# First layer norm of a transformer block: scaling on ScalarE instead of VectorE, its shift on GpSimd, and a two-operation form of the late queries

## Chip, cores and metric

One Trainium2 chip, one of its cores. The metric is the time of one execution on the device in microseconds; the profile adds one execution with its trace.

## The reference

The kernel computes one transformer block over 16 sequences of 256 positions and 128 features, in float32:

```
mod = (silu(c) @ wmod)                     # sa, ca, ga, sb, cb, gb of each sequence
h = layernorm(x) * (1 + ca) + sa           # first layer norm, no learned gain
x = x + ga' * attention(h)                 # 16 heads of 8, rope on Q and K, causal
h = layernorm(x) * (1 + cb) + sb
x = x + gb' * moe(h)                       # groups of 4 sequences in shape only:
                                           # top 2 of 8 experts, capacity, 2 shared experts
```

`layernorm(x)` is `(x - mean) / sqrt(var + 1e-5)` over the 128 features; `ga'` and `gb'` are the gates with a magnitude of at least 0.25. The attention is softmax(QK/sqrt(8)) V Wo.

## The kernel before

The work goes by sequence ("batch", 16 of them) in the attention and by pairs of sequences (8 of them, 512 positions) in the feed-forward part. A batch is two tiles of 128 positions by 128 features; all of x stays on the chip in `x_all`. Each engine has a queue of its own, in which it runs instructions strictly in order and waits at semaphores.

The order in each queue is written down as due times. For each engine and stage there is a time within a period (16.0 for a batch of the attention, 23.6 for a pair of the feed-forward part); stage `s` of batch `n` is due at its time plus `n` periods, and the queue is the list of all stages sorted by due time. So the stages of up to five batches are interleaved. The due times set the order alone; when a stage runs is left to the semaphores.

The stages of the attention that the change and the steps of the prediction touch, for batch `b`:

- `stats` (VectorE, L881 and L884): mean and variance of the two tiles into `mv1`. It waits for the normalised tiles of the batch before.
- `rstd` (GpSimd, L525 and L527): adds the epsilon and raises to the power -0.5, into `rstd1`.
- `norm` (VectorE, L889): `(x - mean) * rstd` into `xn1`, one instruction for each tile, two for a batch. There is one `xn1`; it waits for the transposes of the batch before.
- `x_turn` (TensorE, L1145): transposes the two tiles into `ps_a`. It stands in TensorE's queue behind `max.4` and ahead of `max.5`.
- `h1`, `h1_high` (ScalarE, L696 and L712), `h1_low` (VectorE, L952): modulation, and the split into two float32r halves for the projections.
- `qk.0`, `qk.1`, `v` (TensorE, L1163 to L1165 and L1186), `rope` (VectorE, L966), `add` (GpSimd, L606), `hi` (ScalarE, L729), `lo` (GpSimd, L612), `v_copy` (ScalarE, L722): projections, rope, split of Q and K, values. SyncE writes Q and K to device memory and loads them spread out by head; for batch 0 a part of the loads is issued by ScalarE (`get_first`, L736 and L740).
- `max.r` (TensorE, L1214 for the causal mask and L1216 for the scores), `dmax.r` (VectorE, L974), `neg` (VectorE, L981 and L983), `m_turn` (TensorE, L1227), `m_copy` (ScalarE, L747): twelve rounds of scores for the row maxima, which are then appended to the queries.
- `late_act` (ScalarE, L767) and `late_pool` (GpSimd, L572): the queries of the second half of the positions, spread out by group of heads; two groups on either engine, each a multiplication by a column of ones and zeros (`own`).
- `exp.r` (TensorE, L1250, and L1254 for the last four rounds), `aexp.r` (ScalarE, L757), `mask.u` (GpSimd, L619), `values.u` (TensorE, L1270): twelve rounds of scores, exponentials into `probs`, masks and products with the values. Round `r` of the scores uses one of two banks and waits for the exponential two rounds back.
- `o_turn`, `on_turn`, `wo` (TensorE), `onorm`, `gated` (VectorE), `x1` (GpSimd, L626): output of the attention.

The second layer norm has its scaling on ScalarE already (`norm2`, L833, four tiles for a pair of sequences), as `x * rstd + shift` with both factors from columns, and its shift from two more GpSimd operations behind the power (L638 and L640).

The lists of due times that matter here, of ScalarE and VectorE (the first two parts are prepared for batch `b`; `aexp` of the same batch comes three to four periods later):

```
    ("act", "prepare"): """
        h1 0.00, h1_high 0.95, hi 11.15, v_copy 12.93""",
...
    ("act", "weigh"): """
        aexp.0 50.95, aexp.1 51.10, aexp.2 51.66, aexp.3 52.04, aexp.4 54.74, aexp.5 55.61, aexp.6 56.66,
        aexp.7 56.78, aexp.8 60.27, aexp.9 60.53, aexp.10 60.99, aexp.11 61.83""",
...
    ("dve", "prepare"): """
        stats 0.00, norm 13.84, h1_low 17.07, rope.0 24.42, rope.1 28.58""",
```

Of the kernel before, what the change touches and what calls it, by code (L numbers as in the profile page):

```python
# [10 lines left out]
ALU = mybir.AluOpType  # L11
# [3 lines left out]
P = 128  # L15
B, S, D = 16, 256, 128
NT = S // P
# [58 lines left out]
    ("act", "prepare"): """  # L76
        h1 0.00, h1_high 0.95, hi 11.15, v_copy 12.93""",
    ("act", "reach"): """
# [6 lines left out]
    ("dve", "prepare"): """  # L85
        stats 0.00, norm 13.84, h1_low 17.07, rope.0 24.42, rope.1 28.58""",
    ("dve", "maxima"): """
# [93 lines left out]
def run(engine, stages, early=()):  # L181
    for stage, n in stages_of(engine):
        name, _, k = stage.partition(".")
        if (name, n) in early:
            continue
        if k:
            stages[name](n, int(k))
        else:
            stages[name](n)
# [17 lines left out]
def block_kernel(nc, x, wqkv, wo, gate_w, wgu, wd, c, wmod, rope, out):  # L207
# [3 lines left out]
    with ExitStack() as ctx:  # L211
        def sb(name, shape, dt=F32):
            return ctx.enter_context(nc.sbuf_tensor(name, shape, dt))
# [4 lines left out]
        def sem(name):  # L218
            return ctx.enter_context(nc.semaphore(name))
# [40 lines left out]
        ve1 = sb("ve1", [P, NT])  # L260
        rstd1 = sb("rstd1", [P, NT])
        xn1 = sb("xn1", [P, NT, D])
        h1T = sb("h1T", [P, S])
# [90 lines left out]
        w_loaded, route_consts = sem("w_loaded"), sem("route_consts")  # L354

        ln1_stats, ln1_mv, ln1_var, ln1_rstd, xn1_ready = (
            sem("ln1_stats"), sem("ln1_mv"), sem("ln1_var"), sem("ln1_rstd"), sem("xn1_ready"))
# [155 lines left out]
        def _(pool):  # L513
# [9 lines left out]
            def variance_power(b, mv, ve, rstd, ready, added, done):  # L523
                pool.wait_ge(ready, b + 1)
                g.tensor_scalar(ve[:, :], mv[:, :, 1], EPS, None, ALU.add).then_inc(added, 1)  # L525
                pool.wait_ge(added, b + 1)
                g.tensor_tensor(rstd[:, :], ve[:, :], minus_half[:, 0:ve.shape[1]], ALU.pow).then_inc(done, 1)  # L527

            def rstd_of(b):
                if b > 0:  # L530
                    pool.wait_ge(xn1_ready, NT * b)
                variance_power(b, mv1, ve1, rstd1, ln1_mv, ln1_var, ln1_rstd)

            link(g.memset(ident[:, :], 0.0))
# [30 lines left out]
            def late_by_pool(b, g2):  # L565
                pool.wait_ge(max_put, 16 * NA * (b + 1))
                pool.wait_ge(q_loaded[b % NQ], 16 * 3 * (b // NQ + 1))
                if b == 0:
                    pool.wait_ge(own_made, 1)
                if b >= NL:  # L570
                    pool.wait_ge(exp_scores, NR * (b - NL + 1))
                g.tensor_scalar(q_late[b % NL][0:KM, :, g2, :], q_all[b % NQ][0:KM, :, P:S].bitcast(F32),  # L572
                                own[0:KM, g2:g2 + 1], None, ALU.mult).then_inc(late_odd, 1)

# [99 lines left out]
        def _(act):  # L674
# [20 lines left out]
            def modulated(dst, src, b, which):  # L695
                return s.activation(dst, src, ACT.Identity, scale=mod[:, b, which:which + 1],  # L696
                                    bias=mod[:, b, which + 1:which + 2])

            def h1(b):
# [150 lines left out]
            def y_copy(i):  # L850
# [6 lines left out]
                for j in range(2):  # L857
                    y = ps_b[:, S * j:S * j + S]
                    if i == G - 1:
# [4 lines left out]

            run("act", {"norm2": norm2, "wd_high": wd_high, "hhi": hid_high, "clear_k": clear_k, "clear_v": clear_v, "load_down": load_down, "get_first": get_first, "w_load": w_load, "w_high": w_high, "h1": h1, "h1_high": h1_high, "v_copy": v_copy, "hi": hi, "m_copy": m_copy, "aexp": exp, "late_act": late_by_act, "o_copy": o_copy,
                        "on_copy": on_copy, "h2": h2, "h2hi": h2_high, "silu": silu_of, "y_copy": y_copy})

        @block.vector
        def _(dve):
# [22 lines left out]
            def stats(b):  # L892
                if b == 0:
                    dve.wait_ge(x_first, 16)
                else:
                    dve.wait_ge(x_early if b < 4 else x_rest, 16)
                    dve.wait_ge(xn1_ready, NT * b)
                    dve.wait_ge(ln1_rstd, b)
                layer_stats(b, NT, NT * b, st1, mv1, ln1_stats, ln1_mv)

            def norm(b):
                dve.wait_ge(ln1_rstd, b + 1)
                if b > 0:
                    dve.wait_ge(xT1_ready, b)
                normalised(NT, NT * b, mv1, rstd1, xn1, xn1_ready)

# [13 lines left out]
            v.tensor_copy(cT[:, :], ps_o[:, 0:B]).then_inc(cT_copied, 1)  # L920
            norm(0)
            dve.wait_ge(qkv_loaded, 16 * 2)
# [198 lines left out]
            def hid_low(i, k):  # L1121
# [4 lines left out]

            run("dve", {"wd_low": wd_low, "hlo": hid_low, "gate_sizes": gate_sizes, "h1_low": h1_low, "stats": stats, "norm": norm, "rope": rope_turn, "dmax": row_max, "neg": neg,
                        "onorm": onorm, "gated": gated_of, "stats2": stats2, "route": route,
                        "comb_copy": comb_copy, "h2lo": h2_low, "hid": hidden, "final": final}, {("stats", 0), ("norm", 0)})

# [296 lines left out]
```

## Time and profile before

| | |
|---|---|
| median of 3 runs | 476.04 us (475.17 to 476.6) |
| the profiled execution's own time | 474.54 us |
| its span in the trace | 472.80 us |
| busy: TensorE matmul | 444.7 us (94%), 3120 instructions |
| busy: VectorE | 388.3 us (82%), 839 |
| busy: ScalarE | 307.9 us (65%), 586 |
| busy: GpSimd | 375.1 us (79%), 409 |

The span is what the trace covers; the profiled execution's own time holds what lies around it as well. Busy shares are means over the attention (up to about 285 us) and the feed-forward part behind it; matmuls are pipelined, so TensorE's busy time is not its peak.

### The profile page before, as it was taken

How to read it: one execution, taken by the hardware profiler on the slowest of the kernel's cores; microseconds unless marked ns; L12 is line 12 of the kernel's file. 1: busy time of each engine (PE TensorE's matmuls, PEld its weight loads, DVE VectorE, ACT ScalarE, POOL GpSimd, SP SyncE). 2: the span in 40 equal slices, each digit the busy share in tenths (PEclk: the TensorE clock that was granted, in tenths of full speed). 3: DMA queues.
4: the chain of work that ended last, by engine and by line, in shares of the span. 5: the costliest groups of instructions: out<-in, count | busy, mean ns of one | idle time of the engine just before them, and what ended most of it. 6: DMA issues, size and time to landing. Idle time of an engine off the chain costs nothing.

```text
span 472.8 us, 9588 instructions
## 1 busy us (share of the span) xinstructions
PE 444.7 (94%) x3120; PEld 327.6 (69%) x3150; DVE 388.3 (82%) x839; ACT 307.9 (65%) x586; POOL 375.1 (79%) x409
## 2 busy tenths in 40 slices
PE   3488999999999999999999789999999999999996
PEld 3455677666766677667766467878787868787885
DVE  5668988898988988889876829889797979798865
ACT  8452777776877777777778774747475656465453
POOL 4743888888888787887787879998998888888664
PEclk9999999999999999999999999999999999999999
DMA  7557334333532333333340040404032133240410
GB/s 206 158 153 202 102 120 126 103 107 108 153 113 90 121 96 122 109 99 95 105 132 22 3 180 1 179 3 179 0 126 100 70 133 115 89 177 25 156 70 22
DMA packets 37130, 50.48 MB, mean 107 GB/s; under 512 B 5208, under 2 KB 29816, under 8 KB 36056
## 3 DMA queue, kind: packets, MB, share of 16 engines
q1 hardware_dynamic: 35624, 47.37, 30.8%
q10 hardware_dynamic: 1456, 2.49, 1.8%
q8 instruction: 25, 0.41, 0.3%
q14 instruction: 25, 0.20, 0.1%
HBM read 38.30 MB, written 10.63 MB: 103 GB/s over the span
## 4 chain that ended last, share of the span: by engine, by line
PE 82%; DVE 11%; issue 3%; ACT 2%; POOL 1%; DMA 1%; SPq 0%; DVEq 0%; POOLq 0%; ACTq 0%
PE ps_b L1369 11%; PE ps_s L1216 10%; PE ps_o L1270 9%; PE ps_s L1163 8%; PE ps_s L1165 8%; PE ps_s L1164 8%; PE ps_s L1250 5%; PE ps_s L1214 5%; DVE mx L974 3%; PE ps_s L1254 3%; PE ps_a L1314 1%; PE ps_t L1283 1%; DVE xn L889 1%; PE ps_b L1186 1%; PE ps_b L1163 1%
## 5 line engine op out<-in xcount | busy, mean ns | idle before, releaser
L974 DVE TENSOR_REDUCE mx<-ps_s 128x2 f32<-128x512 f32 (+1 forms) x192 | 125.7, 683 | 28.0 <-PE ps_s L1216 26.2
L757 ACT ACTIVATE probs<-ps_s 128x512 f32<-128x512 f32 x192 | 108.5, 594 | 45.8 <-PE ps_s L1250 26.9
L665 POOL TENSOR_TENSOR v_ones<-v_ones,k_apart 128x512 f32<-128x512 f32 x64 | 99.1, 1564 | 20.0 <-DVE v_ones L1105 13.4
L619 POOL TENSOR_SCALAR_AFFINE_SELECT probs<-probs 128x512 f32<-128x512 f32 (+1 forms) x96 | 75.1, 793 | 29.2 <-ACT probs L757 28.5
L1216 PE MATMUL ps_s<-k_apart,q_all 96*128 96x512 f32 x192 | 95.1, 515 | 1.0 <-DVE mx L974 0.5
L824 ACT ACTIVATE turned<-ps_s 128x512 f32<-128x512 f32 x80 | 47.1, 594 | 45.2 <-PE ps_s L1165 44.5
L1105 DVE TENSOR_TENSOR v_ones<-turned,ps_s 128x512 f32<-128x512 f32 x80 | 54.2, 680 | 23.4 <-ACT turned L824 8.6
L1124 DVE TENSOR_TENSOR q_late<-v_ones,q_late 128x512 fp32r<-128x512 f32 x64 | 60.5, 947 | 1.3 <-ACT q_late L848 0.8
L848 ACT ACTIVATE q_late<-v_ones 128x512 fp32r<-128x512 f32 x64 | 40.3, 630 | 27.2 <-POOL v_ones L665 25.9
L572 POOL TENSOR_SCALAR q_late<-q_all,own 104x512 fp32r<-104x512 f32 x32 | 50.2, 1578 | 4.2 <-DMA q_all<-mT 4.1
L1270 PE MATMUL ps_o<-probs,v_ones 128*32 128x128 f32 (+1 forms) x1024 | 51.6, 330 | 1.4 <-POOL probs L619 1.4
L1214 PE MATMUL ps_s<-mask_q,ident_b 128*128 128x256 bf16 (+1 forms) x162 | 49.3, 304 | 2.3 <-issue 1.3
L1369 PE MATMUL ps_b<-q_late,q_all 128*128 128x512 f32 (+1 forms) x192 | 50.9, 384 | 0.1
L1250 PE MATMUL ps_s<-q_all,k_apart 104*128 104x256 f32 x256 | 48.3, 291 | 0.4 <-DMA q_all<-mT 0.2
L646 POOL TENSOR_TENSOR ex<-euler,ldif 128x32 f32<-128x32 f32 x8 | 46.3, 5782 | 0.0
L1214 PEld LDWEIGHTS ps_s<-mask_q,ident_b 128*128 128x128 bf16 x192 | 18.5, 96 | 38.6 <-DVE mx L974 17.8
L1250 PEld LDWEIGHTS ps_s<-q_all,k_apart 104*128 104x128 f32 x256 | 40.6, 190 | 4.0 <-DMA q_all<-mT 0.9
L1369 PEld LDWEIGHTS ps_b<-q_late,q_all 128*128 128x128 f32 x192 | 35.5, 188 | 7.1 <-DVE q_late L1124 0.3
L1270 PEld LDWEIGHTS ps_o<-probs,v_ones 128*32 128x32 f32 x1024 | 26.4, 109 | 19.0 <-issue 8.6
L1216 PEld LDWEIGHTS ps_s<-k_apart,q_all 96*128 96x128 f32 x192 | 38.4, 200 | 1.0
L1163 PE MATMUL ps_s<-hilo,wgu_hi 128*128 128x512 f32 x80 | 33.3, 417 | 0.0
L1163 PE MATMUL ps_s<-gates_mid,wgu_hi 128*128 128x512 f32 x80 | 32.9, 412 | 0.0
(187 smaller groups left out, 952.4 us busy)
## 6 DMA issues: line engine op xcount, KB each, us to landing
k_apart<-comb_rows SPq DMA_DIRECT2D x8, 2048.0 KB, 7.1
qk_rows<-hilo SPq DMA_DIRECT2D x32, 256.0 KB, 2.3
k_apart<-qk_rows SPq DMA_DIRECT2D x188, 32.0 KB
q_all<-qk_rows SPq DMA_DIRECT2D x45, 128.0 KB, 2.9
k_late<-qk_rows SPq DMA_DIRECT2D x48, 64.0 KB, 2.0
out<-x_all SPq DMA_DIRECT2D x7, 256.0 KB, 2.5
wmod_sb<-in_wgu ACTq DMA_DIRECT2D x5, 256.0 KB, 3.1
q_all<-mT SPq DMA_DIRECT2D x64, 8.0 KB
```

Source lines behind the costliest of these rows:

```text
L619: g.affine_select(out=v, in_=v, compare_op=ALU.is_ge, fill=0.0, base=0, pattern=[[0, NA if u < NG else 2 * NA], [1, P]], channel_multiplie ...
L665: g.tensor_tensor(h, h, w.rearrange("i (t e p) -> i e t p", t=T, e=E)[:, k - NSH], ALU.mult).then_inc(hid_weighed, 1)
L757: s.activation(probs[u][:, 512 * half:512 * half + 512], ps_s[2 + r % 2][:, :], ACT.Exp, scale=SCALE).then_inc(exp_done, 1)
L974: v.reduce_max(mx[:, 1 if heads == 2 else 0, NG * a + head:NG * a + head + heads], ps_s[r % 2][:, :].rearrange("p (g q) -> p g q", g=heads ...
L1105: v.tensor_tensor(hid[(NX * i + k) % NH], silu[k % 2], ps_s[2 * (k % 2) + 1][:, :], ALU.mult).then_inc(hid_ready, 1)
L1124: v.tensor_tensor(hid_lo[n % NH], hid[(NX * i + k) % NH], hid_hi[n % NH].bitcast(F32), ALU.subtract).then_inc(hid_lo_done, 1)
L1163: mm(dst, w_hi, x_hi, start=True, stop=False)
L1214: mm(view[:, :, keys - P:keys], ident_b[:, :], mask_q[:, 0:heads, :], start=True, stop=False, skip_group_check=True)
L1216: mm(view[:, :, :], q_all[b % NQ][0:KS, a, P * t:P * t + P], k_apart[b % NQ][0:KS, a, head:head + heads, 0:keys], start=False, stop=True, ...
L1250: ins = mm(bank[:, S * m:S * m + S], k_apart[b % NQ][0:KM, a, g, 0:P], q_all[b % NQ][0:KM, a, :], start=m == 0, stop=m == 1, skip_group_ch ...
L1270: ins = mm(ps_o[W * a:W * a + W, row:row + w], v_ones[b % NV][:, t, NG * a + g, :], probs[NG + a // 2 if t else u][:, at:at + w], start=u ...
L1369: ins = mm((ps_b, ps_o)[j][:, 0:cols.stop - cols.start], w, part[:, cols], start=k == 0, stop=k == NX - 1 and m == 2, skip_group_check=True)
```

## The change

The scaling of the first layer norm is written as `x * rstd + shift` with `shift = -mean * rstd`. GpSimd makes the shift with two more operations behind each `rstd`, into a new column `shift1`. For batches 1 to 15 ScalarE does the scaling, as a stage `norm` of its own list with the due time -3.00; batch 0 keeps VectorE's instruction, at the same place in VectorE's queue. VectorE's `stats` waits for the shift of the batch before instead of its `rstd`. Apart from this, GpSimd's late queries get a second operation: the product with `own` is multiplied by 1.0.

```diff
     ("act", "prepare"): """
-        h1 0.00, h1_high 0.95, hi 11.15, v_copy 12.93""",
+        norm -3.00, h1 0.00, h1_high 0.95, hi 11.15, v_copy 12.93""",
...
     ("dve", "prepare"): """
-        stats 0.00, norm 13.84, h1_low 17.07, rope.0 24.42, rope.1 28.58""",
+        stats 0.00, h1_low 17.07, rope.0 24.42, rope.1 28.58""",
...
                 variance_power(b, mv1, ve1, rstd1, ln1_mv, ln1_var, ln1_rstd)
+                pool.wait_ge(ln1_rstd, b + 1)
+                g.tensor_tensor(ve1[:, :], mv1[:, :, 0], rstd1[:, :], ALU.mult).then_inc(ln1_mean, 1)
+                pool.wait_ge(ln1_mean, b + 1)
+                g.tensor_scalar(shift1[:, :], ve1[:, :], -1.0, 1.0, ALU.mult, ALU.mult).then_inc(ln1_shift, 1)
...
                 g.tensor_scalar(q_late[b % NL][0:KM, :, g2, :], q_all[b % NQ][0:KM, :, P:S].bitcast(F32),
-                                own[0:KM, g2:g2 + 1], None, ALU.mult).then_inc(late_odd, 1)
+                                own[0:KM, g2:g2 + 1], 1.0, ALU.mult, ALU.mult).then_inc(late_odd, 1)
...
+            def norm(b):
+                act.wait_ge(ln1_shift, b + 1)
+                act.wait_ge(xT1_ready, b)
+                for t in range(NT):
+                    s.activation(xn1[:, t, :], x_all[:, NT * b + t, :], ACT.Identity, scale=rstd1[:, t:t + 1],
+                                 bias=shift1[:, t:t + 1]).then_inc(xn1_ready, 1)
...
                     dve.wait_ge(xn1_ready, NT * b)
-                    dve.wait_ge(ln1_rstd, b)
+                    dve.wait_ge(ln1_shift, b)
                 layer_stats(b, NT, NT * b, st1, mv1, ln1_stats, ln1_mv)
 
-            def norm(b):
-                dve.wait_ge(ln1_rstd, b + 1)
-                if b > 0:
-                    dve.wait_ge(xT1_ready, b)
-                normalised(NT, NT * b, mv1, rstd1, xn1, xn1_ready)
+            def norm_first():
+                dve.wait_ge(ln1_rstd, 1)
+                normalised(NT, 0, mv1, rstd1, xn1, xn1_ready)
...
-            norm(0)
+            norm_first()
```

## Rows read from the trace of the kernel before

**Rows 1.** The page's chain that ended last, by engine.
```profile
PE 82%; DVE 11%; issue 3%; ACT 2%; POOL 1%; DMA 1%; SPq 0%; DVEq 0%; POOLq 0%; ACTq 0%
```
**Rows 2.** Busy time by stretch: its length, then each engine's.
```profile
60.00:224.00 164.00, 161.66 (x1492) 115.11 (x1506) 146.64 (x284) 121.65 (x247) 135.70 (x148) 1.00 0.36 109
```
**Rows 3.** The same, from one h1 to the next: PE, PEld, DVE, ACT, POOL.
```profile
59.17:73.90 14.73, 14.72 (x138) 10.49 (x138) 12.34 (x27) 11.36 (x23) 11.25 (x13) 1.00 0.32 98
...
103.46:119.27 15.81, 14.76 (x138) 10.49 (x138) 14.32 (x27) 11.42 (x24) 13.09 (x15) 1.00 0.44 132
119.27:134.80 15.53, 14.98 (x138) 10.50 (x138) 14.70 (x27) 11.82 (x24) 13.48 (x15) 1.00 0.40 120
...
208.91:223.78 14.87, 14.78 (x138) 10.51 (x138) 13.37 (x27) 10.90 (x23) 11.91 (x14) 1.00 0.35 105
```
**Rows 4.** Single lines' instructions: duration in ns, least/median/most, first and last start.
```profile
L981 DVE TENSOR_SCALAR neg_mx<-mx x16: 182/184/1204, 40.9 to 261.0; 128x32 fp32r<-128x32 f32 x16
...
L889 DVE TENSOR_SCALAR xn<-x_all,mv,rstd x32: 334/412/1717, 5.5 to 219.5; 128x128 f32<-128x128 f32 x32
...
L833 ACT ACTIVATE gates_ends<-x_all,shift,rstd x32: 477/480/497, 247.8 to 413.5; 128x128 f32<-128x128 f32 x32
...
L572 POOL TENSOR_SCALAR q_late<-q_all,own x32: 1565/1572/1742, 47.1 to 273.6; 104x512 fp32r<-104x512 f32 x32
```
**Rows 5.** Timeline of VectorE: the norms of batches 11 and 12.
```profile
159.80 1.67 DVE L889 TENSOR_SCALAR xn<-x_all,mv,rstd 128x128 f32<-128x128 f32 x2
...
174.67 0.67 DVE L889 TENSOR_SCALAR xn<-x_all,mv,rstd 128x128 f32<-128x128 f32 x2
```
**Rows 6.** Timeline of all engines ahead of the transposes of batch 12.
```profile
176.50 0.42 ACT L722 ACTIVATE v_ones<-ps_b 128x128 f32<-128x128 f32 x2
...
177.33 0.39 PE L1254 MATMUL ps_s<-q_late,k_late 104*128 104x512 f32 x1
...
177.76 1.20 ACT L757 ACTIVATE probs<-ps_s 128x512 f32<-128x512 f32 x2 [0.84 <-PE ps_s L1254]
...
178.63 0.38 PE L1145 MATMUL ps_a<-ident,xn 128*128 128x128 f32 x2
```
**Rows 7.** The chain of waits from 224 to 290 us: start, length, what.
```profile
245.84 0.22 POOL ve L525
...
247.25 0.21 POOL ve L638
...
247.55 0.21 POOL shift L640
...
272.85 0.87 ACT gates_ends L833 x2
...
273.77 0.66 PE ps_a L1308 x4
```
**Rows 8.** Timeline of all engines: GpSimd's sum for rope in a steady batch.
```profile
157.53 1.28 POOL L606 TENSOR_TENSOR qk<-turned 128x512 f32<-128x512 f32 x1 [1.00 <-DVE turned L966]
```
**Rows 9.** Groups of GpSimd's instructions by form: the narrow masks.
```profile
L619 POOL TENSOR_SCALAR_AFFINE_SELECT probs<-probs 128x512 f32<-128x512 f32 x64 | 40.1, 641 | 2.3 <-ACT probs L757 1.8
```
**Rows 10.** Timeline of TensorE near 264 us.
```profile
264.15 0.64 PE L1270 MATMUL ps_o<-probs,v_ones 128*32 128x256 f32 x8 [1.20 <-POOL probs L619]
```
**Rows 11.** Timelines of ScalarE and of TensorE in the first 36 us.
```profile
17.81 0.43 ACT L722 ACTIVATE v_ones<-ps_b 128x128 f32<-128x128 f32 x2
...
21.69 1.38 ACTq L736 DMA_DIRECT2D q_all<-qk_rows  x3
...
30.70 3.62 ACT L682 ACTIVATE k_apart<-probs 128x4096 fp32r<-128x4096 f32 x1
...
30.33 0.27 PE L1214 MATMUL ps_s<-mask_q,ident_b 128*128 128x256 bf16 x1 [0.97 <-issue]
...
33.37 0.38 PE L1145 MATMUL ps_a<-ident,xn 128*128 128x128 f32 x2
```
**Rows 12.** All waits, longest in total first: us, times, longest.
```profile
PEld ps_s L1214 <- DVE mx L974: 17.8, 45, 0.7
```

More of the change, by code:

```diff
@@ L261, in block_kernel @@
         rstd1 = sb("rstd1", [P, NT])
+        shift1 = sb("shift1", [P, NT])
         xn1 = sb("xn1", [P, NT, D])
@@ L354, in block_kernel @@
         w_loaded, route_consts = sem("w_loaded"), sem("route_consts")
+        ln1_mean, ln1_shift = sem("ln1_mean"), sem("ln1_shift")
         ln1_stats, ln1_mv, ln1_var, ln1_rstd, xn1_ready = (
@@ L863, in y_copy @@
                                  scale=gb[:, 2 * i + j:2 * i + j + 1]).then_inc(y_copied, 1)
-            run("act", {"norm2": norm2, "wd_high": wd_high, "hhi": hid_high, "clear_k": clear_k, "clear_v": clear_v, "load_down": load_down, "get_first": get_first, "w_load": w_load, "w_high": w_high, "h1": h1, "h1_high": h1_high, "v_copy": v_copy, "hi": hi, "m_copy": m_copy, "aexp": exp, "late_act": late_by_act, "o_copy": o_copy,
-                        "on_copy": on_copy, "h2": h2, "h2hi": h2_high, "silu": silu_of, "y_copy": y_copy})
+            run("act", {"norm": norm, "norm2": norm2, "wd_high": wd_high, "hhi": hid_high, "clear_k": clear_k, "clear_v": clear_v, "load_down": load_down, "get_first": get_first, "w_load": w_load, "w_high": w_high, "h1": h1, "h1_high": h1_high, "v_copy": v_copy, "hi": hi, "m_copy": m_copy, "aexp": exp, "late_act": late_by_act, "o_copy": o_copy,
+                        "on_copy": on_copy, "h2": h2, "h2hi": h2_high, "silu": silu_of, "y_copy": y_copy}, {("norm", 0)})
         @block.vector
@@ L1125, in hid_low @@
                                 ).then_inc(hid_lo_done, 1)
-            run("dve", {"wd_low": wd_low, "hlo": hid_low, "gate_sizes": gate_sizes, "h1_low": h1_low, "stats": stats, "norm": norm, "rope": rope_turn, "dmax": row_max, "neg": neg,
+            run("dve", {"wd_low": wd_low, "hlo": hid_low, "gate_sizes": gate_sizes, "h1_low": h1_low, "stats": stats, "rope": rope_turn, "dmax": row_max, "neg": neg,
                         "onorm": onorm, "gated": gated_of, "stats2": stats2, "route": route,
-                        "comb_copy": comb_copy, "h2lo": h2_low, "hid": hidden, "final": final}, {("stats", 0), ("norm", 0)})
+                        "comb_copy": comb_copy, "h2lo": h2_low, "hid": hidden, "final": final}, {("stats", 0)})
         @block.tensor
```

## Prediction

> **What bounds the kernel now.** I read the page's chain of waits first: it runs on TensorE for 82% of the span and on VectorE for 11% [rows 1]. The reader should see from this that TensorE sets the time almost everywhere. The busy times by stretch sharpen it: from 60 to 224 us, where the first layer norm of batches 5 to 15 lies, TensorE works 161.66 of 164.00 us [rows 2]. Nothing that relieves another engine can win more than 2.3 us there, and anything that makes TensorE wait is paid in full.
>
> Then the same view batch by batch, cut at the starts of h1 on ScalarE [rows 3]. Eleven batches take 223.78 - 59.17 = 164.61 us. The shortest takes 14.73 us with 14.72 of it TensorE's. Two take 15.81 and 15.53 us, 1.88 us over the shortest together; the other nine add up to 133.27 us, 0.70 us more than nine times 14.73. VectorE's negation of the maxima takes 184 ns in the median and took 1204 ns in one of the two long ones [rows 4], while GpSimd worked on its sum for rope; TensorE's turn of the maxima waits for it.
>
> Last, the norm itself. On VectorE one instruction took 334 ns at best, 412 in the median, 1717 at worst [rows 4]; the pair took 0.67 us for batch 12 and 1.67 us for batch 11 [rows 5]. Twelve of the sixteen pairs in the timeline were long, yet nine batches together lost only 0.70 us: VectorE's lost time is mostly not TensorE's.
>
> **The change, part by part.** *Norm off VectorE.* This frees 0.67 to 1.67 us of VectorE a batch. What TensorE can get back is the 0.70 us that nine batches lie above the floor. I take 0.5 us in all (ends 0 and 0.7).
>
> *Norm on ScalarE.* Its due time is -3.00 in a period of 16. The copy of the values is due at 12.93, which is -3.07 of the next batch; the eleventh exponential (aexp.10) of the batch four behind is due at 60.99, which is -3.01. So from batch 4 on the queue reads: copy of the values, aexp.10, norm, aexp.11, h1. The norm is not in the gap behind the copy; it is behind an exponential that waits for TensorE. Around the norm of batch 12 [rows 6] the copy ends at 176.92, ScalarE then idles 0.84 us until TensorE's scores exp.10 end (177.33 + 0.39 = 177.72), and aexp.10 starts at 177.76. TensorE meanwhile goes on through max.3, exp.11 and max.4 to the transposes of the norm, x_turn, at 178.63.
>
> Now place the pair there. Two activations of 594 ns take 1.09 us back to back in the timeline, so the next one starts 0.50 us behind the first: 178.26. The price of the pair is in the trace, because the second layer norm runs the same form on ScalarE: 480 ns each, hardly varying [rows 4], the last two in 0.87 us, and the transposes that waited for them began 0.05 us later (273.77 - 272.85 - 0.87) [rows 7]. So x_turn starts at 178.26 + 0.87 + 0.05 = 179.18 instead of 178.63: TensorE waits 0.55 us. Everything behind x_turn in its queue (max.5, the values, the next batch's scores) moves along, and TensorE has no slack to take it up. The wait is measured from exp.10, which is TensorE's own work, so it comes back each batch. Batches 4 to 15 make twelve: 12 x 0.55 = 6.6 us. The ends are 0.45 (ScalarE's overlap better by a tenth) and 0.71 (no overlap, and the weight load of the transposes laid bare): 5.4 to 8.5 us. Behind the norm on ScalarE stand aexp.11 and h1; aexp.11 would end 1.28 + 0.59 = 1.87 us after aexp.10 began, about when x_turn's result reaches h1, so h1 pays nothing more. GpSimd's sixth mask waits for aexp.11 and moves with TensorE to within 0.1 us.
>
> A rule of the Trainium skill speaks against this move: "ScalarE: Activation LUTs", Rules for kernel authors, wants additions and multiplications on VectorE rather than ScalarE. By it the pair loses 0.2 us on ScalarE; the trace agrees for a short pair (0.67 us against 0.87) and not for a long one (1.67); neither difference is the 0.55 us, which comes from the place in the queue.
>
> *Two more operations on GpSimd for the shift.* The same two stand in the second layer norm: from the start of one to the start of the next 0.30 us, 0.21 us each [rows 7], so about 0.57 us behind each rstd. In a steady batch the sum for rope (add) waited 1.00 us for VectorE with GpSimd idle [rows 8], so 0.57 us, and 0.1 us from the mask, are covered in an ordinary batch. rstd is ready well ahead of the norm. Without that cover add would be late, and the negation that it holds up with it; this is so in the two long batches, where 0.65 us would be added to each.
>
> *Later queries with two multiplications.* Today one takes 1572 ns for 512 columns [rows 4]. No row has the new form at this size. On four columns one operation took 0.22 us and two 0.21 us [rows 7], so the second is not dear in itself. Below, the bound is the mask over as many columns, 0.64 us [rows 9]; above, twice today's, 3.14 us. I take 1.1 us, between the mask and today: the pair then gives GpSimd back 0.95 us a batch. In ordinary batches nobody waits for it. In the two long ones it outweighs the 0.65 us by 0.3 and takes back perhaps 0.5 us in all. Near 264 us TensorE waited 1.20 us for masks that stood behind the late queries and the router's power on GpSimd [rows 10]: 0.8 us there. Together -1.3 us (ends -2.7 at 0.64; +1.3 at no change).
>
> The "GPSIMD Engine Reference", section 3.1, of the Trainium skill has bodies of up to two operations an element bound by the ports, with 769 ns measured for 512 elements of its best loop. The row of 1572 ns disagrees for the form in use; by the page the new pair would cost 1.54 us, an estimate, and give back 1.6 us instead of 0.95, and the sum would be near +5.2 us.
>
> *The start.* Batch 0 stays on VectorE. Norm 1 now stands behind the copy of the values of batch 0, which ends at 18.24, and GpSimd's 0.57 us push that back too: 18.8 + 0.87 gives x_turn of batch 1 at about 19.7, two microseconds later than before. VectorE's lead covers that for the low half of h1. But ScalarE issues the first loads of queries behind it, 21.69 before, about 23.7 after, and norm 2 stands behind a 3.62 us clearing from 30.70, so that x_turn of batch 2 (33.37) can come at 34.6 only [rows 11]. The first maxima at 30.33 waited 0.97 us for no engine, which I read as the loads that SyncE issues, so the late ScalarE loads may hide. I take +0.9 us (ends -0.5, if the earlier projection of batch 1 pulls the clearing forward, and +2.0, if the loads pass through).
>
> **Sum.** 6.6 - 0.5 - 1.3 + 0.9 = +5.7 us against the profiled execution's 474.54 us (span 472.80, 1.74 around it): 480.2. The median of the runs shown is 1.5 us higher, 476.04, so the forecast for a median is 481.7 us. With the ends: 5.4 - 0.7 - 2.7 - 0.5 = +1.5 and 8.5 + 1.3 + 2.0 = +11.8.
>
> **Rivals.** *VectorE was the real pace (faster).* TensorE's mask loads waited 17.8 us for row maxima, 45 times [rows 12]. If these waits were lost matmul time and came from the norm ahead of the maxima, three a batch at the mean of 0.40 us, 1.2 us, twelve batches would win 14.4 us, less 6.6: about 469 us. It decides from 0.55 us a batch upwards. Against it: the matmuls fill 14.72 of 14.73 us [rows 3]: the loads run ahead beside them. Chance 0.10.
>
> *The norm slips into ScalarE's gap.* If it ran in the 0.84 us ahead of aexp.10, x_turn would not wait; what is left is -0.5 - 1.3 + 0.9: 475.1 us, no change. The due times say otherwise by 0.01. Chance 0.08, with it all other ways in which the wait is mostly hidden.
>
> *A smaller wait and a fast GpSimd.* Lower ends throughout: 476.04 + 1.5 to 3: 478 us. Chance 0.17.
>
> *Two multiplications cost double.* GpSimd gets 3.1 + 0.65 us more a batch against 1.00 us of cover and some 0.5 us before the turn of the maxima: 2.3 us x 12 = 28 us, near 510 us. The four-column rows speak against it. Chance 0.04.
>
> The forecast, 479.5 to 486.5 us, has 0.61. A measurement here tells about 0.3% (1.4 us) from no change. Faster 0.11 (the first rival and a little), same 0.11, slower 0.78. The range 476.3 to 486.5 leaves out the first rival, half of the second, the dear multiplication and a tail above.
>
> **What would show it.** Right: in the changed profile x_turn (the transposes of xn) heads a wait of TensorE for ScalarE's xn, about 0.5 us, twelve times; batches take 15.2 to 15.4 us; xn on ScalarE takes 480 ns; VectorE is much less busy and gives TensorE nothing. Wrong: batches under 14.8 us, or x_turn without a wait (then the order on ScalarE is not as I read it), or batches over 16 us with the turn of the maxima waiting (then GpSimd is the cause).

## The result, and the profile after

The changed kernel takes 480.15 us in the median (479.28 to 481.04), against 476.60 us (475.17 to 477.55) for the kernel before in the same comparison: a ratio of 1.0066, 95% interval 1.0037 to 1.0096. The change costs some 3 us. The forecast was 481.7 us, with 479.5 to 486.5 as its likely range; the median lies near the lower end of that range. The profiled executions, on which the prediction's sum rests, lie further apart: 479.47 us (span 477.7) after 474.54 us (span 472.80), +4.9 us where the sum said +5.7.

The page of the changed kernel: busy time of each engine, then the chain that ended last, by engine and by line.
```profile
PE 446.7 (94%) x3150; PEld 328.4 (69%) x3150; DVE 368.3 (77%) x809; ACT 317.9 (67%) x616; POOL 357.4 (75%) x441
...
PE 80%; DVE 7%; ACT 5%; issue 4%; POOL 2%; DMA 1%; SPq 0%; POOLq 0%; DVEq 0%; ACTq 0%
PE ps_b L1380 11%; PE ps_o L1281 9%; PE ps_s L1174 8%; PE ps_s L1175 7%; PE ps_s L1176 7%; PE ps_s L1227 7%; PE ps_s L1225 6%; PE ps_s L1261 6%; PE ps_s L1265 3%; ACT xn L709 2%; DVE mx L985 2%; PE ps_a L1325 1%; PE ps_t L1294 1%; PE ps_a L1156 1%; PE ps_t L1309 1%
```
VectorE is 20 us less busy (388.3 before) and has gone from 11% of the chain to 7% [rows 1]. ScalarE has gone from 2% to 5%, and the line that brings it in is the norm itself, `xn` at L709. In the changed kernel the norm on ScalarE is L709, `x_turn` L1156, `h1` L702, the late queries of GpSimd L578, `aexp` L770.

Busy time by stretch in the changed kernel: 60 to 224 us, then single batches, from one h1 to the next (the columns of [rows 2, 3]).
```profile
60.00:224.00 164.00, 158.71 (x1479) 112.82 (x1479) 129.83 (x258) 125.04 (x260) 120.22 (x165) 1.00 0.38 111
61.11:76.43 15.32, 14.93 (x140) 10.55 (x138) 11.96 (x25) 12.00 (x25) 10.15 (x15) 1.00 0.34 104
107.08:123.38 16.30, 14.92 (x140) 10.55 (x138) 12.96 (x25) 12.07 (x25) 11.98 (x17) 1.00 0.44 127
123.38:139.00 15.62, 15.22 (x144) 10.56 (x144) 13.03 (x26) 12.37 (x26) 12.29 (x17) 1.00 0.42 125
```
An ordinary batch takes 15.32 us, against a shortest of 14.73 before. The granted clock is 1.00 in both, so the clock is not the difference. Of the 0.59 us, 15.32 - 14.93 = 0.39 us is time in which TensorE is idle; the rest stands in its busy time (14.93 against 14.72 us), in which the ends of matmuls are modelled. What TensorE waited for (us in total, times, longest):
```profile
PE ps_a L1156 <- ACT xn L709: 9.8, 14, 3.8
...
PE ps_t L1238 <- DVE neg_mx L994: 1.8, 2, 1.0
```
Fourteen waits for `xn`: those of batches 1 and 2, and one in each batch from 4 to 15, which comes to (9.8 - 3.77 - 1.39) / 12 = 0.39 us each. The timeline shows the start, then the norm of batch 12 (start, length, engine, what), then two waits of TensorE near the end of the attention:
```profile
19.09 0.87 ACT L709 ACTIVATE xn<-x_all,shift,rstd 128x128 f32<-128x128 f32 x2
20.02 0.69 PE L1156 MATMUL ps_a<-ident,xn 128*128 128x128 f32 x2 [3.77 <-ACT xn L709]
...
35.59 0.44 PE L1156 MATMUL ps_a<-ident,xn 128*128 128x128 f32 x2 [1.39 <-ACT xn L709]
...
182.73 0.60 ACT L770 ACTIVATE probs<-ps_s 128x512 f32<-128x512 f32 x1 [0.86 <-PE ps_s L1265]
182.89 0.40 PE L1265 MATMUL ps_s<-q_late,k_late 104*128 104x512 f32 x1
183.22 0.86 ACT L709 ACTIVATE xn<-x_all,shift,rstd 128x128 f32<-128x128 f32 x2
183.28 0.48 PE L1227 MATMUL ps_s<-k_apart,q_all 96*128 96x512 f32 x1
184.14 0.44 PE L1156 MATMUL ps_a<-ident,xn 128*128 128x128 f32 x2 [0.38 <-ACT xn L709]
...
270.38 0.64 PE L1281 MATMUL ps_o<-probs,v_ones 128*32 128x256 f32 x8 [0.42 <-POOL probs L625]
...
273.68 0.74 PE L1261 MATMUL ps_s<-q_all,k_apart 104*128 104x256 f32 x4 [1.00 <-DMA q_all<-mT]
```
The rows from 182.73 on are the picture of [rows 6] with the norm in it; that at 270.38 answers to [rows 10]. ScalarE idles 0.86 us, runs aexp.10 at 182.73 and only then the norm, 183.22 to 184.08; TensorE has finished max.4 and stands until 184.14. From the start of aexp.10 to x_turn it is now 1.41 us; it was 178.63 - 177.76 = 0.87, so x_turn comes 0.54 us later.

The lines that changed (mean ns of one after the comma; the late queries lie between 687 and 943 ns, with a median of 702):
```profile
L709 ACT ACTIVATE xn<-x_all,shift,rstd 128x128 f32<-128x128 f32 x30 | 13.0, 482 | 0.0
...
L578 POOL TENSOR_SCALAR q_late<-q_all,own 104x512 fp32r<-104x512 f32 x32 | 24.8, 784 | 3.3 <-DMA q_all<-mT 3.2
```

Where the span's 4.9 us went, by the starts of h1: the fifth h1 moves from 59.17 to 61.11 (+1.94); the next eleven batches take 169.55 instead of 164.61 us (+4.94); from the last h1 to the end it is 477.7 - 230.66 = 247.04 instead of 249.02 us (-1.98).

### The profile page after: what moved, and what is told of

The parts are those of the page before. It is cut to its first block, busy times and chain, and to the rows that moved or that the text cites. A ratio compares the mean times of both kernels' runs of the same rounds, so it can differ in the third digit from the quotient of the medians.

```text
span 477.7 us, 9650 instructions
## 1 busy us (share of the span) xinstructions
PE 446.7 (94%) x3150; PEld 328.4 (69%) x3150; DVE 368.3 (77%) x809; ACT 317.9 (67%) x616; POOL 357.4 (75%) x441
## 4 chain that ended last, share of the span: by engine, by line
PE 80%; DVE 7%; ACT 5%; issue 4%; POOL 2%; DMA 1%; SPq 0%; POOLq 0%; DVEq 0%; ACTq 0%
PE ps_b L1380 11%; PE ps_o L1281 9%; PE ps_s L1174 8%; PE ps_s L1175 7%; PE ps_s L1176 7%; PE ps_s L1227 7%; PE ps_s L1225 6%; PE ps_s L1261 6%; PE ps_s L1265 3%; ACT xn L709 2%; DVE mx L985 2%; PE ps_a L1325 1%; PE ps_t L1294 1%; PE ps_a L1156 1%; PE ps_t L1309 1%
## 5 line engine op out<-in xcount | busy, mean ns | idle before, releaser
L770 ACT ACTIVATE probs<-ps_s 128x512 f32<-128x512 f32 x192 | 108.2, 592 | 42.5 <-PE ps_s L1261 25.7
L671 POOL TENSOR_TENSOR v_ones<-v_ones,k_apart 128x512 f32<-128x512 f32 x64 | 99.6, 1572 | 18.5 <-DVE v_ones L1116 16.8
L1227 PE MATMUL ps_s<-k_apart,q_all 96*128 96x512 f32 x192 | 95.1, 515 | 0.0
L1225 PE MATMUL ps_s<-mask_q,ident_b 128*128 128x256 bf16 (+1 forms) x192 | 60.9, 317 | 1.7 <-DVE mx L985 1.0
L1281 PE MATMUL ps_o<-probs,v_ones 128*32 128x128 f32 (+1 forms) x1024 | 51.6, 330 | 0.4 <-POOL probs L625 0.4
L1225 PEld LDWEIGHTS ps_s<-mask_q,ident_b 128*128 128x128 bf16 x192 | 18.5, 97 | 35.6 <-issue 17.8
L1227 PEld LDWEIGHTS ps_s<-k_apart,q_all 96*128 96x128 f32 x192 | 38.2, 199 | 1.2
L1281 PEld LDWEIGHTS ps_o<-probs,v_ones 128*32 128x32 f32 x1024 | 26.4, 109 | 18.1 <-issue 8.9
L612 POOL TENSOR_TENSOR qk<-turned 128x512 f32<-128x512 f32 x16 | 20.5, 1284 | 17.6 <-DVE turned L977 17.6
```

What stands on the lines that cost most here:

```text
L671: g.tensor_tensor(h, h, w.rearrange("i (t e p) -> i e t p", t=T, e=E)[:, k - NSH], ALU.mult).then_inc(hid_weighed, 1)
L770: s.activation(probs[u][:, 512 * half:512 * half + 512], ps_s[2 + r % 2][:, :], ACT.Exp, scale=SCALE).then_inc(exp_done, 1)
L1225: mm(view[:, :, keys - P:keys], ident_b[:, :], mask_q[:, 0:heads, :], start=True, stop=False, skip_group_check=True)
L1227: mm(view[:, :, :], q_all[b % NQ][0:KS, a, P * t:P * t + P], k_apart[b % NQ][0:KS, a, head:head + heads, 0:keys], start=False, stop=True, ...
L1281: ins = mm(ps_o[W * a:W * a + W, row:row + w], v_ones[b % NV][:, t, NG * a + g, :], probs[NG + a // 2 if t else u][:, at:at + w], start=u ...
```

## Experiments

Each kernel was timed in turn with the kernel before on the same chip; ratios are to those runs, whose medians were 475.37 to 475.80 us. "Batches" are distances between starts of h1.

**The place in ScalarE's queue (e1_gap).** One number of the changed kernel is different: the norm sorts ahead of aexp.10 and aexp.9 instead of behind them.
```diff
-        norm -3.00, h1 0.00, h1_high 0.95, hi 11.15, v_copy 12.93""",
+        norm -3.05, h1 0.00, h1_high 0.95, hi 11.15, v_copy 12.93""",
```


> The changed kernel with one due time altered: the norm on ScalarE at -3.05 instead of -3.00, so that it stands between the copy of the values (-3.07) and aexp.10 (-3.01). Theory, the transposes wait because the norm stands behind an exponential that waits for TensorE: from batch 4 on the pair runs in the 0.84 us in which ScalarE idled, the 0.4 us waits of TensorE for xn go, batches take 14.75 us instead of 15.32, and the time falls by some 7 us, to about 473 us, below the kernel before. Rival, ScalarE's scaling is late or dear wherever it stands: the time stays near 480 us. Rival, GpSimd's two more operations set the longer batch: it stays near 480 us too.

Measured: 473.66 us, ratio 0.9947 (0.9927 to 0.9967). The timeline of e1_gap, around the norm of batch 12:
```profile
176.50 0.42 ACT L735 ACTIVATE v_ones<-ps_b 128x128 f32<-128x128 f32 x2
176.82 0.86 ACT L709 ACTIVATE xn<-x_all,shift,rstd 128x128 f32<-128x128 f32 x2
177.34 0.40 PE L1265 MATMUL ps_s<-q_late,k_late 104*128 104x512 f32 x1
...
177.78 1.20 ACT L770 ACTIVATE probs<-ps_s 128x512 f32<-128x512 f32 x2
...
178.33 0.49 PE L1227 MATMUL ps_s<-k_apart,q_all 96*128 96x512 f32 x1
178.65 0.39 PE L1156 MATMUL ps_a<-ident,xn 128*128 128x128 f32 x2
```
The pair fills the idle time behind the copy of the values, aexp.10 starts at its old time, and x_turn waits for nobody. Ordinary batches are back at 14.72 to 14.82 us. The same work is 6.5 us quicker than in the changed kernel by the two medians, 5.7 by the two ratios and 5.8 by the two profiled spans (471.9 against 477.7); the eleven batches between the fifth and the last h1 give 6.14 of it (163.41 against 169.55). The twelve waits came from the due time alone. The same number also takes the norm of batch 2 ahead of ScalarE's 3.6 us clearing, so that its transposes wait no more (ScalarE, then TensorE, in e1_gap):
```profile
30.53 0.87 ACT L709 ACTIVATE xn<-x_all,shift,rstd 128x128 f32<-128x128 f32 x2
...
33.29 0.38 PE L1156 MATMUL ps_a<-ident,xn 128*128 128x128 f32 x2
```

**The two halves (e2_late_only, e3_norm_only).** e2 is the kernel before with only the second multiplication; e3 is the changed kernel without it.
```diff
-                                own[0:KM, g2:g2 + 1], None, ALU.mult).then_inc(late_odd, 1)
+                                own[0:KM, g2:g2 + 1], 1.0, ALU.mult, ALU.mult).then_inc(late_odd, 1)
```


> The kernel before with the second multiplication in the late queries alone. Theory, in the steady batches nobody waits for them and what they give back lies in the two long batches and behind 250 us: 784 ns each as in the changed kernel, 2 to 3.5 us faster than before, about 473.5 us, steady batches still 14.73 to 14.95 us. Rival, the gain behind 224 us in the changed kernel came from the norm: no change, 476.6 us.

> The changed kernel with the late queries back at one operation. Theory: batches of 15.32 us stay as they are, GpSimd's cover still suffices, and the two long batches and the part behind 224 us lose what the quick late queries gave: 482.5 to 484 us. Rival, the quick late queries delay TensorE through the turn of the maxima: 478 us or less.

Measured: e2 472.95 us, ratio 0.9948 (0.9922 to 0.9974); e3 483.22 us, ratio 1.0156 (1.0128 to 1.0185). The halves add up within the noise: alone the late queries win 2.7 us and the norm costs 7.6 us, together 4.9 us, where the changed kernel's ratio says 3.1 us (1.8 to 4.6). On top of the norm the late queries win 3.1 us by the medians of e3 and the changed kernel and 4.3 us by their ratios. e2 is also no slower than e1 (472.95 against 473.66 us, ratios 0.9948 and 0.9947): what e1 wins over the kernel before is what the late queries win alone, and moving the norm into the gap is not shown to win anything. Windows of e3, two batches in which GpSimd was late:
```profile
107.73:124.16 16.43, 14.93 (x138) 10.55 (x138) 13.09 (x25) 12.07 (x26) 13.71 (x17) 1.00 0.47 126
202.22:218.66 16.44, 14.94 (x138) 10.55 (x138) 13.10 (x25) 11.66 (x25) 13.71 (x17) 1.00 0.31 95
```
and what TensorE waited for in e3:
```profile
PE ps_t L1238 <- DVE neg_mx L994: 5.2, 6, 1.1
```
Six waits for the negated maxima instead of two: without the quick late queries GpSimd's two operations for the shift do push its sum for rope into the negation, and in more batches than the two that were long before. In the batch from 202.22 the sum runs from 211.42 to 212.69 and the negation, 184 ns in the median, from 211.40 to 212.74.

**Any second operation? (e8_late_add).** The kernel before, with `0.0, ALU.mult, ALU.add` in place of `None, ALU.mult` at L572.

> The kernel before with GpSimd's late queries given a second operation of another kind: the product with own plus 0.0 instead of times 1.0. Theory (any second operation takes GpSimd out of the slow one-operation form): the instruction takes 0.78 us as in e2_late_only, the time is 473 us. Rival (only two multiplications are quick): 1.57 us or more an instruction, 475.5 us or more.

Measured: 473.50 us, ratio 0.9938 (0.9915 to 0.9960). GpSimd's line in e8:
```profile
L572 POOL TENSOR_SCALAR q_late<-q_all,own 104x512 fp32r<-104x512 f32 x32 | 24.7, 784 | 6.3 <-DMA q_all<-mT 6.2
```
784 ns again: it is not the kind of the second operation. With one operation the same shape took 1572 ns in the median [rows 4].

**Is VectorE's time free? (e4_twice, e7_twice_later).** The kernel before, with the pair done a second time into a spare tile: in e4 inside `norm`, ahead of the real one; in e7 as a stage of its own behind max.6's reduction.
```diff
+                for t in range(NT if b > 0 else 0):
+                    if b > 1:
+                        dve.wait_ge(xn_again, NT * (b - 1))
+                    v.tensor_scalar(xn_spare[:, t, :], x_all[:, NT * b + t, :], mv1[:, t, 0:1], rstd1[:, t:t + 1],
+                                    ALU.subtract, ALU.mult).then_inc(xn_again, 1)
...
-        stats 0.00, norm 13.84, h1_low 17.07, rope.0 24.42, rope.1 28.58""",
+        stats 0.00, again 2.00, norm 13.84, h1_low 17.07, rope.0 24.42, rope.1 28.58""",
```


> The kernel before with VectorE's norm of batches 1 to 15 done twice, first into a spare tile that nobody reads. Theory, TensorE is the pace and VectorE's norm almost free: 0.7 to 1.7 us more of VectorE a batch cost at most some 0.3 us a batch, 477 to 481 us. Rival, VectorE's row maxima pace TensorE: the load is passed on, 12 batches at 0.7 to 1.7 us, 485 to 496 us.

> The kernel before with the same pair of VectorE instructions added as in e4_twice (same shape, into a spare tile, batches 1 to 15), but at another place in VectorE's queue: behind the seventh row maxima (due 2.00), where VectorE waited 1.10 us for TensorE in a steady batch, and not directly behind the norm. One factor is the variance in place of its power, which leaves the instruction's shape alone. Theory (place decides: the pair delayed the first maxima of a batch, whose bank TensorE needs next, and VectorE has room elsewhere): most of e4_twice's 9.7 us goes: 476 to 479 us. Rival (VectorE's total load is the limit, 82% busy with an extra 0.7 to 1.7 us a batch being too much anywhere): 483 to 488 us, as e4_twice.

Measured: e4 485.35 us, ratio 1.0199 (1.0169 to 1.0230), outside the theory's range and inside the rival's; e7 475.14 us, ratio 0.9980 (0.9958 to 1.0003), which is no change and less than the theory allowed. What TensorE waited for in e4:
```profile
PE ps_s L1223 <- DVE mx L981: 9.9, 13, 2.3
```
The timeline of e4 (VectorE's pairs, GpSimd's `lo`, the maxima behind them):
```profile
183.11 0.66 DVE L910 TENSOR_SCALAR xn_spare<-x_all,mv,rstd 128x128 f32<-128x128 f32 x2
183.69 1.56 DVE L891 TENSOR_SCALAR xn<-x_all,mv,rstd 128x128 f32<-128x128 f32 x2
183.85 1.32 POOL L614 TENSOR_TENSOR hilo<-qk,hilo 128x512 fp32r<-128x512 f32 x1 [0.41 <-ACT hilo L731]
185.17 3.39 DVE L981 TENSOR_REDUCE mx<-ps_s 128x2 f32<-128x512 f32 x5
...
185.95 0.58 PE L1223 MATMUL ps_s<-k_apart,q_all 96*128 96x512 f32 x1 [0.57 <-DVE mx L981]
```
The pairs hold VectorE until 185.2, then five reductions run without a pause, and TensorE's third round of maxima (max.2) waits 0.57 us for the bank that the first of them empties. Ordinary batches of e4 take 15.3 to 15.5 us. One batch, from 91.47 to 109.85, takes 18.38 us, 2.57 more than the longest before: both pairs are long there (1.55 and 2.37 us), TensorE stands 2.26 us for the maxima, and from 106.27 on the granted clock is 0.52 in the mean, near the lower of its two levels (1.2 GHz), with scores of 0.78 us instead of 0.48. So a part of e4's 9.7 us is this one batch. In e7 the pair stands where VectorE had waited 1.10 us for TensorE. The timeline of e7:
```profile
182.23 0.94 DVE L914 TENSOR_SCALAR xn_spare<-x_all,mv 128x128 f32<-128x128 f32 x2
183.41 0.69 DVE L984 TENSOR_REDUCE mx<-ps_s 128x2 f32<-128x512 f32 x1 [0.24 <-PE ps_s L1226]
```
and an ordinary batch of e7 is 14.73 to 14.93 us, as in the kernel before. A pair of the same shape costs 9.7 us in one place and nothing in the other (in e7 it takes 0.89 to 1.00 us between 60 and 230 us): at this load VectorE is no limit, there is only a place without room, and that is where the norm stood.

**TensorE's side of the wait (e6_turn_later, e9_both_later).** The changed kernel with the norm left at -3.00; TensorE reaches x_turn later. In e6 x_turn goes behind two products with the values; e9 also takes max.5 behind them.
```diff
-        x_turn 0.00, qk.0 3.36, qk.1 6.24, v 10.03""",
+        x_turn 0.80, qk.0 3.36, qk.1 6.24, v 10.03""",
...
-        max.0 28.13, max.1 28.38, max.2 29.00, max.3 30.13, max.4 31.21, max.5 32.49, max.6 32.90,
+        max.0 28.13, max.1 28.38, max.2 29.00, max.3 30.13, max.4 31.21, max.5 32.75, max.6 32.90,
```


> The changed kernel as it is (norm at -3.00 on ScalarE), with one number of TensorE's list changed: x_turn is due at 0.80 instead of 0.00, so that two products with the values (values.2 and values.3 of an earlier batch, together about 1.3 us) stand ahead of it. Theory (TensorE lost 0.54 us a batch because x_turn headed its queue while xn was not there): the wait for xn disappears from TensorE's steady batches, batches go back to 14.7 to 14.9 us, and the time is 474 us (473 to 475.5), if the projections have the 0.8 us of slack behind h1. Rival (the wait moves on: h1 comes later and qk.0 waits for its halves instead): batches stay at 15.2 us or more and the time at 479 to 482 us, with TensorE's wait at the projections. Rival (the slow batches came from ScalarE's or GpSimd's added work and not from x_turn's wait): batches stay at 15.3 us without any wait for xn.

> The kernel of e6_turn_later with one more due time of TensorE's list changed: max.5 at 32.75 instead of 32.49, so that the two products with the values stand ahead of max.5 as well as of the transposes of the norm. In e6_turn_later batches took 15.00 us against 14.73, and max.5, now directly behind max.4, came 0.24 us later behind it than TensorE's pace (183.04 against 182.48 + 0.32) while its mask load waited 0.39 us for VectorE's row maxima. Theory (the transposes had filled the time in which VectorE empties that bank, and with them gone TensorE waits for VectorE): with the products in between the wait goes, batches take 14.7 to 14.8 us and the time is 473.5 to 475 us, 3 us below e6_turn_later. Rival (the 0.27 us come from h1 standing 1 us later in the batch, through the projections): batches stay at 15.0 us and the time at 477 to 478 us. Rival (the maxima behind it come late in turn and VectorE's chain up to the negation grows): batches of 15.1 us or more with TensorE's turn of the maxima waiting.

Measured: e6 477.48 us, ratio 1.0031 (1.0014 to 1.0047), between the theory and its rival, with ordinary batches of 15.00 us; e9 473.63 us, ratio 0.9944 (0.9916 to 0.9972), as expected. The timeline of e6 (L1225 and L1227 are max.4, then max.5; L1281 the values):
```profile
182.44 0.10 PEld L1225 LDWEIGHTS ps_s<-mask_q,ident_b 128*128 128x128 bf16 x1 [0.40 <-DVE mx L985]
...
182.48 0.48 PE L1227 MATMUL ps_s<-k_apart,q_all 96*128 96x512 f32 x1
183.04 0.10 PEld L1225 LDWEIGHTS ps_s<-mask_q,ident_b 128*128 128x128 bf16 x1 [0.39 <-DVE mx L985]
183.08 0.58 PE L1227 MATMUL ps_s<-k_apart,q_all 96*128 96x512 f32 x1
183.59 1.07 PE L1281 MATMUL ps_o<-probs,v_ones 128*32 128x256 f32 x16
184.59 0.44 PE L1156 MATMUL ps_a<-ident,xn 128*128 128x128 f32 x2
```
The wait for `xn` is gone from these batches, and max.5, now right behind max.4, waits for VectorE's maxima instead: 0.60 us from one to the next, where TensorE needs 0.32 us for max.4 when nothing is in the way (178.33 to 178.65 in the timeline of e1_gap). x_turn had been the work that covered this. With the values in between (e9) the batch closes; windows of e9:
```profile
167.25:181.95 14.70, 14.68 (x137) 10.61 (x139) 12.11 (x25) 11.78 (x26) 10.70 (x16) 1.00 0.33 106
```

**Versions that beat both (e5_best, e10_all_in, e11_order_only).** e5 is e1 with the norms of batches 1 and 2 on VectorE; e10 is e9 with the same; e11 is the kernel before with quick late queries and e9's order on TensorE, its norm still on VectorE.
```diff
+        stats 0.00, norm 13.84, h1_low 17.07, rope.0 24.42, rope.1 28.58""",
...
+                        "comb_copy": comb_copy, "h2lo": h2_low, "hid": hidden, "final": final}, {("stats", 0), ("norm", 0)} | {("norm", n) for n in range(3, B)})
```


> The changed kernel with the norm's due time at -3.05 (as in e1_gap) and the norms of batches 1 and 2 on VectorE again, at their old place; ScalarE scales batches 3 to 15. Theory (what e1_gap still loses against the late queries alone is the start: norm 1 behind ScalarE's first copy of the values, norm 2 behind the 3.62 us clearing): x_turn of batch 2 comes about 1.3 us earlier than in the changed kernel, steady batches stay at 14.7 to 14.8 us, and the time is 472 us (471 to 473), at or just below that of e2_late_only. Rival (the start's delay was not the norms' place but GpSimd's two more operations, or is swallowed later): the time stays at e1_gap's 473.7 us. Rival (VectorE's relief is worth something once the start is right): below 471 us with batches under 14.7 us.

> The kernel of e9_both_later (TensorE's max.5 and the transposes of the norm behind two products with the values; norm on ScalarE at -3.00) with the norms of batches 1 and 2 on VectorE again. Theory (e9's steady batches of 14.70 us are the best seen, and its start lost some 2 us against e5_best through norms 1 and 2): batches stay at 14.70 us, the fifth h1 comes 1 to 2 us earlier than at 62.34, and the time is 471.5 to 473 us, below e9_both_later. Rival (the start is late because the transposes stand later in TensorE's queue, whoever scales): 473 to 474.5 us.

> The kernel before with the second multiplication of the late queries (e2_late_only) and with TensorE's two due times of e9_both_later (transposes 0.80, max.5 32.75); the norm stays on VectorE. Theory (the norm's place on ScalarE or VectorE is worth nothing once nobody waits for it; what e9_both_later wins over e1_gap's 14.75 us batches is TensorE's order): batches of 14.70 to 14.75 us, 472 to 473.5 us, the same as e9_both_later and e10_all_in. Rival (VectorE's relief counts once TensorE's order leaves it room): batches of 14.8 us or more here, and the time 1.5 us or more above e10_all_in.

Measured: e5 472.44 us, ratio 0.9924 (0.9898 to 0.9950); e10 472.62 us, ratio 0.9932 (0.9906 to 0.9958); e11 474.50 us, ratio 0.9972 (0.9948 to 0.9995). Windows of e11, two batches in a row:
```profile
167.08:181.83 14.75, 14.74 (x137) 10.59 (x139) 12.76 (x27) 11.13 (x24) 10.29 (x14) 1.00 0.34 105
181.83:196.69 14.86, 14.76 (x137) 10.60 (x139) 13.66 (x27) 10.67 (x22) 10.28 (x14) 1.00 0.33 106
```
and its timeline at the norms of these two batches, with GpSimd's `lo`:
```profile
175.79 0.67 DVE L889 TENSOR_SCALAR xn<-x_all,mv,rstd 128x128 f32<-128x128 f32 x2
176.54 1.28 POOL L612 TENSOR_TENSOR hilo<-qk,hilo 128x512 fp32r<-128x512 f32 x1 [0.41 <-ACT hilo L729]
...
190.54 1.67 DVE L889 TENSOR_SCALAR xn<-x_all,mv,rstd 128x128 f32<-128x128 f32 x2
190.84 1.29 POOL L612 TENSOR_TENSOR hilo<-qk,hilo 128x512 fp32r<-128x512 f32 x1
192.13 3.39 DVE L974 TENSOR_REDUCE mx<-ps_s 128x2 f32<-128x512 f32 x5
```
With the norm on VectorE a batch takes 14.75 us where the pair is short and 14.86 us where it is long; with the norm on ScalarE (e10) the ordinary ones take 14.69 to 14.74 us, beside three long ones of 15.04, 15.66 and 15.71. So VectorE's relief is real and small, 0.64 us over the eleven batches (164.78 against 164.14), the rival's side of e11; e1 against e2, which differ in the same way, gives 0.66 (163.41 against 164.07). The rest of the 1.9 us between e10 and e11 lies behind the last h1 (245.28 us to the end against 246.82). There TensorE in e11 stands 1.16 us ahead of a mask at 249.78, for no engine that the profile shows. e1 has such a wait too, 1.43 us at 248.84; the kernel before, the changed kernel, e2 and e10 have none. What causes it stays open. e5's theory had the wrong start: in e1 x_turn of batch 2 came at 33.29 already, and in e5 at 33.77, so only batch 1 was left to gain, and the fifth h1 came at 59.85 against 59.99; the 1.2 us between the medians of e1 and e5 can't be told from no difference. And e10's fifth h1 came 0.46 us earlier than e9's, not 1 to 2. Of the versions below 473 us (e2, e5, e10) none is shown to be the best.

## Why the prediction was right

*The place in the queue: right, and it decides.* The norm ran behind aexp.10, x_turn headed a wait for `xn` in each of batches 4 to 15, and the pair took 0.86 us. The price was 15.32 - 14.73 = 0.59 us a batch, 7.1 us in all, for 12 x 0.55 = 6.6; x_turn came 0.54 us later, of which the trace shows 0.39 as TensorE's idle time. e1 takes the cause away and leaves the work: the eleven batches come back by 6.14 us. In the gap the pair costs nothing on ScalarE that the runs could tell (e1 against e2). The Trainium skill's rule to multiply on VectorE ("ScalarE: Activation LUTs", Rules for kernel authors) decided nothing, as the prediction had it.

*VectorE's relief: right.* The eight ordinary batches after add up to 122.60 us, 0.04 over eight times 15.32; before, nine were 0.70 over the floor. That is -0.66 us for the -0.5 taken. In the changed kernel alone it could also come from the longer batch, which leaves VectorE more room; but e1 against e2 gives 0.66 over eleven batches without the wait, and e10 against e11 0.64. The rival in which VectorE is the pace fell with e1: no batch well under the floor, 14.72 us at least but for one of 14.52. But the sentence that VectorE's lost time is mostly not TensorE's holds in one direction only. e4 shows that the time in front of the first maxima was used up: the longest pairs already cost 0.1 us each, and a second pair 0.6 us.

*Late queries: right in kind, size too small, and partly by another wait.* Of the ends, 0.64 and 3.14 us around the 1.1 us taken, the measured 0.78 us lies near the lower. The term was put at -1.3 us with -2.7 as its lower end; in these two executions it measures -2.9. The long batches lie 16.30 + 15.62 + 15.03 - 3 x 15.32 = 0.99 us over the new pace instead of 1.88 over the old: -0.89 for the -0.5 taken. Behind the last h1 it is -1.98 for -0.8. There the row that was priced behaved as priced, TensorE's wait for masks falling from 1.20 us [rows 10] to 0.42. But that gain was lost again at the next scores, whose wait for the maxima's DMA rose from 0.23 to 1.00 us. What was won came mostly from another wait, of TensorE for GpSimd's counts in the router, which is gone in the changed kernel and in e2. The prediction did not name this wait. The timeline of TensorE in the kernel before, behind [rows 10]:
```profile
266.68 0.74 PE L1250 MATMUL ps_s<-q_all,k_apart 104*128 104x256 f32 x4 [0.23 <-DMA q_all<-mT]
...
269.89 0.19 PE L1323 MATMUL ps_a<-sel_b,before_b 128*128 128x32 bf16 x1 [1.22 <-POOL past L655]
```
e2 puts the whole term at 2.7 us (1.2 to 3.7 by its ratio), e3 at 3.1 by the medians and 4.3 by the ratios. How it divides is less sure: in the profiled execution of e2 the eleven batches give 0.54 us (164.07 against 164.61) and the part behind them 1.33 (247.69 against 249.02). By "GPSIMD Engine Reference" of the Trainium skill, section 3.1, the pair would take 1.54 us, an estimate from its 769 ns; the two take 1.57 in the mean. That figure is near the new form's mean and not near the old form's.

*GpSimd's shift: right, as a conditional.* It lies under the wait for rope as long as the late queries are quick. Without them (e3) the long batches grow and more of them appear, six waits for the negation.

*The start: right in kind, 1.35 us for 0.9* (1.94 less the first of the twelve waits, 0.59): x_turn of batch 1 at 20.02 for 19.7, of batch 2 at 35.59 for 34.6. An execution's start can differ by as much without the norm: in e8, which leaves the norm as it was, the fifth h1 came at 60.52 instead of 59.17, behind a wait of 1.94 us for a load of queries. So 1.35 us is the reading of one pair of executions.

The terms as measured: 7.1 - 0.7 - 2.9 + 1.4 = 4.9 us. They divide one pair of profiled spans, so that they add up tests nothing; the tests are e1 for the wait, e2 and e3 for the late queries, e1 against e2 for the relief. The start has none. By this division the sum was 0.8 us too high because the late queries were priced nearer to today's duration than to that of the masks, the wait and the start being a little too low: errors of both signs, which cancel in part. The profiled execution of before was 2.1 us under its median in this comparison and that of after 0.7 under its own, which is why the medians differ by 3.6 us only.

The rival in which the norm slips into the gap did not happen, but e1 makes it happen: 475.1 us forecast, less the 1.6 us by which the late queries gave more, is 473.5; measured 473.66. That it fits so closely is partly luck: e1's start, its relief and its wait of 1.43 us behind the last h1 are not the ones of that sum.

## What to carry to other kernels

In an in-order queue an operation costs what stands ahead of it: look up the instruction before it and ask whose work that waits for, since 0.05 in a due time turned a change that costs 3 us into one that wins 2. Then ask what each part of a change wins alone: those 2 us are what the late queries win without the norm's move (e2). When a consumer is moved instead, look at what it was covering: x_turn had filled the time in which VectorE empties a bank, and the stall came back one instruction further. A balance between two engines can be read in one direction only: that taking work away wins little does not say that adding some is free, and where it is added (e4, e7) decides more than how much.

## What the hardware showed unexpectedly

GpSimd's multiplication by a column over 104x512 took 1572 ns in the median with one operation [rows 4] and 784 ns in the mean with two, whether the second multiplies by 1.0 (e2, after) or adds 0.0 (e8). Why the one-operation form is the slow one no run here tells.

VectorE's pair for the norm is long, in most batches, where GpSimd's `lo` starts inside it. In e11 `lo` starts 0.75 us after the start of a pair of 0.67 us, and 0.30 us after that of one of 1.67 us, which ends about when `lo` does; in the ordinary batches of e4 the long pair is the first or the second of the two, whichever meets `lo`. In e4's batch of 18.38 us both are long: the first meets another subtraction of GpSimd (`wgu_lo`, 101.34 to 102.62), the second `lo`. The section "Who interferes with whom" of "SBUF — State Buffer" in the Trainium skill has the two engines share a pair of ports, of which an instruction of one can shut out the other for its whole length; the rows agree. On ScalarE all thirty instructions of this scaling took 477 to 491 ns in the changed kernel; from batch 4 on `lo` has ended before they start, and in batches 1 and 3, where `lo` runs beside them, the pair takes 0.87 and 0.86 us like the others.
